# Attention start: first 512 keys and queries transferred ahead of the rest, with fewer and moved memsets

### Which function is being tuned?

```python
# four layers on x[1, 2048, 512]; xn = layernorm(x)
x = x + L0_attn(xn) + L0_ffn(xn)   # running sum of k*v, gated; weights looked up in a table
x = x + L1_attn(xn) + L1_ffn(xn)   # 8 heads of 16, causal softmax
x = x + L2_attn(xn) + L2_ffn(xn)   # length-1 attention; 64 experts, top 4
x = x + L3_attn(xn) + L3_ffn(xn)   # 16 heads of 32, causal; and 16 heads with one shared key and value
# the softmax attention of layers 1 and 3:
scores = einsum('bhqd,bhkd->bhqk', Q, K) * scale
scores = where(causal, scores, -inf)
out = einsum('bhqk,bhkd->bhqd', softmax(scores), V)
```

### Which lines change?

The keys and queries of the first group are fetched in this order: the first 512 columns of `kst`, the queries of block one, the first 512 columns of `kf`, the other 1536 columns of `kst`, the queries of block two, the other columns of `kf`, and then the output weights (before: first the output weights, all of `kst`, the queries of block one, all of `kf`, the queries of block two). Block one waits for the first parts alone. In layer 3 the memset of `kf` is gone, and SyncE waits for no memset. In layer 1 VectorE keeps the memset of `kf`, and GpSimd does those of `qst` and `kst`. Eight more pieces of block two (2 * TPB, TPB = 4) come before the first step, in both layers.

```diff
-    per_step, done = [], turn_item[0] + 1
+    per_step, done = [], turn_item[0] + 1 + 2 * TPB
     ahead = done
...
+        kst_first, kf_first = tally("kst_first"), tally("kf_first")
...
-        NREADY = 2 if whole else 3
+        NREADY = 1 if whole else 3
...
-                def fetch_keys_halves(u):
+                def fetch_keys_halves(u, cols=slice(0, T), tl=None):
...
-                            src = k_p[which, q.n * G * dh:(q.n + 1) * G * dh, :].rearrange("(g d) t -> d g t", g=G)
-                            sp.dma_start(kst[dst, q.keys, :, :], src).then_inc(kst_in[q.keys].sem, 16)
-
-                def fetch_keys(u):
+                            src = k_p[which, q.n * G * dh:(q.n + 1) * G * dh, cols].rearrange("(g d) t -> d g t", g=G)
+                            sp.dma_start(kst[dst, q.keys, :, cols], src).then_inc(tl.sem, 16)
+
+                def fetch_keys(u, cols=slice(0, T), tl=None):
...
-                sp.wait_ge(ready.sem, NREADY)
+                if not whole:
+                    sp.wait_ge(ready.sem, NREADY)
+                fetch_keys_halves(0, slice(0, TB), kst_first)
+                fetch_queries(0)
+                fetch_keys(0, slice(0, TB), kf_first)
+                fetch_keys_halves(0, slice(TB, T))
+                fetch(1)
+                fetch_keys(0, slice(TB, T))
                 load(sp, core, finish.pairs)
-                fetch(0)
-                fetch(1)
...
-                        pe.wait_ge(kst_in[keys].sem, kst_loads(u, keys))
+                        if b == 0:
+                            pe.wait_ge(kst_first.sem, 64)
+                        else:
+                            pe.wait_ge(kst_in[keys].sem, kst_loads(u, keys))
...
-                        pe.wait_ge(kf_in[keys].sem, kf_loads(u, keys))
+                        if b == 0:
+                            pe.wait_ge(kf_first.sem, 16 * (1 if whole else G))
+                        else:
+                            pe.wait_ge(kf_in[keys].sem, kf_loads(u, keys))
...
             def _(pool):
+                if not whole:
+                    pool.memset(qst[64:128, :, :, :], 0.0).then_inc(ready.sem, 1)
+                    pool.memset(kst[64:128, :, :, :], 0.0).then_inc(ready.sem, 1)
...
-                dve.memset(kf[:, :, :], 1.0).then_inc(ready.sem, 1)
                 if whole:
                     dve.memset(ones_b[:, :], 1.0).then_inc(ready.sem, 1)
                 else:
-                    dve.memset(kst[64:128, :, :, :], 0.0).then_inc(ready.sem, 1)
-                    dve.memset(qst[64:128, :, :, :], 0.0).then_inc(ready.sem, 1)
+                    dve.memset(kf[:, :, :], 1.0).then_inc(ready.sem, 1)
```

More of the change, by code:

```diff
@@ L920, in _ @@
             def _(sp):
-                def fetch_keys_halves(u):
+                def fetch_keys_halves(u, cols=slice(0, T), tl=None):
                     q = quads[u]
-                    k_p = sources[q.source][3]
+                    k_p, tl = sources[q.source][3], tl or kst_in[q.keys]
                     for n, which in enumerate((0, 1, 0, 1)):
@@ L926, in fetch_keys_halves @@
                         if q.shared:
-                            sp.dma_start(kst[dst, q.keys, 0, :], k_p[which, :, :]).then_inc(kst_in[q.keys].sem, 16)
+                            sp.dma_start(kst[dst, q.keys, 0, cols], k_p[which, :, cols]).then_inc(tl.sem, 16)
                         else:
-                            src = k_p[which, q.n * G * dh:(q.n + 1) * G * dh, :].rearrange("(g d) t -> d g t", g=G)
-                            sp.dma_start(kst[dst, q.keys, :, :], src).then_inc(kst_in[q.keys].sem, 16)
-                def fetch_keys(u):
+                            src = k_p[which, q.n * G * dh:(q.n + 1) * G * dh, cols].rearrange("(g d) t -> d g t", g=G)
+                            sp.dma_start(kst[dst, q.keys, :, cols], src).then_inc(tl.sem, 16)
+                def fetch_keys(u, cols=slice(0, T), tl=None):
                     q = quads[u]
-                    k_f = sources[q.source][2]
+                    k_f, tl = sources[q.source][2], tl or kf_in[q.keys]
                     if whole and not q.shared:
-                        sp.dma_start(kf[:, q.keys, :], k_f[q.n * P:(q.n + 1) * P, :]).then_inc(kf_in[q.keys].sem, 16)
+                        sp.dma_start(kf[:, q.keys, cols], k_f[q.n * P:(q.n + 1) * P, cols]).then_inc(tl.sem, 16)
                         return
@@ L939, in fetch_keys @@
                         h = 0 if q.shared else G * q.n + g
-                        sp.dma_start(kf[32 * g:32 * g + dh, q.keys, :], k_f[h * dh:(h + 1) * dh, :])\
-                          .then_inc(kf_in[q.keys].sem, 16)
+                        sp.dma_start(kf[32 * g:32 * g + dh, q.keys, cols], k_f[h * dh:(h + 1) * dh, cols])\
+                          .then_inc(tl.sem, 16)
                 def fetch_queries(b):
```

### What does the profiler show before the change?

The page is one execution under the profiler, slowest core; times in us unless marked ns, Lnnn a source line. Parts: engine busy times, 40 slices in busy tenths (PEclk is TensorE's granted clock), DMA queues, the critical chain, the costliest instruction groups (busy, mean ns, idle before and its releaser), DMA issues. The chain is left out here.

```text
span 4396.8 us, 50673 instructions
## 1 busy us (share of the span) xinstructions
PE 3981.4 (91%) x19844; PEld 1667.9 (38%) x19844; DVE 2066.8 (47%) x3984; ACT 1321.2 (30%) x1895; POOL 299.4 (7%) x336
## 2 busy tenths in 40 slices
PE   7999998899987987999989279987899999999998
PEld 3444443344432323444467234432233333333333
DVE  6765501212216724222122455546666666677661
ACT  5556600111102541111022012211334444444442
POOL 1100000000000111122100511000000000000000
PEclk8999999999996967999999689997999999999999
DMA  6010101000003002000199632222111110001001
GB/s 249 12 54 20 33 10 74 38 15 14 15 0 55 20 8 90 25 21 15 51 334 343 188 117 81 67 87 55 46 40 45 35 30 26 21 17 25 21 4 39
DMA packets 130903, 268.10 MB, mean 61 GB/s; under 512 B 19508, under 2 KB 62132, under 8 KB 128272
## 3 DMA queue, kind: packets, MB, share of 16 engines
q1 hardware_dynamic: 107024, 216.16, 15.5%
q0 software_dynamic: 12288, 28.21, 2.2%
q10 hardware_dynamic: 11392, 20.98, 1.3%
HBM read 181.57 MB, written 89.06 MB: 62 GB/s over the span
## 5 line engine op out<-in xcount | busy, mean ns | idle before, releaser
L1128 DVE TENSOR_REDUCE part_max<-ps 128x1 f32<-128x512 f32 (+2 forms) x1600 | 898.0, 603 | 485.8 <-PE ps L1021 479.1
L1109 ACT ACTIVATE expT<-ps 128x1024 f32<-128x1024 f32 (+3 forms) x800 | 673.0, 893 | 974.6 <-PE ps L1056 820.9
L1021 PE MATMUL ps<-kst,qst 128*128 128x512 bf16 (+4 forms) x1600 | 483.4, 365 | 41.3 <-DVE part_max L1128 39.3
L1050 PE MATMUL ps<-qf,kf 32*128 32x512 f32 (+6 forms) x3200 | 425.6, 603 | 21.7 <-ACT expT L1109 9.8
L286 PE MATMUL ps<-xn,wf 128*128 128x512 f32 x832 | 361.2, 596 | 10.7 <-DVE wf L1468 10.7
L286 PE MATMUL ps<-xn_all,w_ring 128*128 128x512 f32 (+1 forms) x704 | 303.8, 594 | 2.8 <-PEq L496 2.8
L1070 PE MATMUL ps<-expT,ones 128*32 128x512 f32 (+3 forms) x2560 | 293.2, 530 | 0.0
L419 ACT ACTIVATE cand<-bit,table,step 128x256 f32<-128x256 int32 x528 | 265.9, 587 | 30.3 <-DVE bit L435 30.3
L286 PE MATMUL ps<-xn_all,wa 128*128 128x512 f32 x512 | 231.0, 613 | 30.4 <-DVE qg L598 19.1
L1021 PEld LDWEIGHTS ps<-kst,qst 128*128 128x128 bf16 (+1 forms) x1600 | 134.9, 99 | 302.4 <-DVE part_max L1128 232.0
L286 PEld LDWEIGHTS ps<-xn,wf 128*128 128x128 f32 x832 | 158.8, 191 | 209.6 <-issue 198.7
(11 more groups left out here) (259 smaller groups left out, 4360.3 us busy)
## 6 DMA issues: line engine op xcount, KB each, us to landing
w_exp<-in_L_we SPq DMA_DIRECT2D x64, 768.0 KB, 5.3
slots_x<-zero SPq DMA_DIRECT2D x4, 4096.0 KB, 27.0
xe<-slots_x SPq DMA_DIRECT2D x64, 256.0 KB, 7.7
slots_y<-ye ACTq DMA_DIRECT2D x64, 256.0 KB, 6.5
qst<-q_p SPq DMA_DIRECT2D x128, 128.0 KB, 3.1
q_p<-halves SPq DMA_DIRECT2D x36, 256.0 KB, 2.8
idx<-in_L_idx SPq DMA_DIRECT2D x66, 128.0 KB, 2.0
wf<-in_L_wq SPq DMA_DIRECT2D x3, 2816.0 KB, 16.8
```

The source lines that it names most:

```text
L1021: pe.matmul(k.ps[:, bank, 0:width], qst[0:K_M, b % 2, g, i * P:(i + 1) * P], kst[0:K_M, keys, 0 if quads[u].shared else g, c * TB:c * TB + ...
L1050: m = pe.matmul(k.ps[:, g, cols], kf[at:at + K_S, keys, j * P:(j + 1) * P], qf[at:at + K_S, slot, cols], start=not diagonal, stop=not whol ...
L1109: act.activation(expT[:, s % 2, heads, span(s)], k.ps[:, heads, span(s)], ACT.Exp, scale=scale).then_inc(exp_done.sem, 1)
L1128: dve.tensor_reduce(part_max[:, b % 2, TPB * g + i, c:c + 1], k.ps[:, bank, 0:width], X_AXIS, ALU.max).then_inc(max_emptied.sem, 1)
```

### How fast was the old version?

| what | value |
|---|---|
| time, median of 3 runs | 4394.33 us (4389.24 to 4395.66) |
| the profiled execution | 4398.62 us, span 4396.8 us |
| PE busy (TensorE matmul) | 3981.4 us, 91% |
| DVE busy (VectorE) | 2066.8 us, 47% |
| ACT busy (ScalarE) | 1321.2 us, 30% |
| POOL busy (GpSimd) | 299.4 us, 7% |
| granted TensorE clock, mean | 0.942 of full speed |

### What was predicted before the run?

TensorE is busy over 95% of layer 3's attention once it runs, so an earlier start goes almost whole into the end. Layer 3's 14 us and layer 1's 8 us sum to 22 us less: 4372 us, range 4361 to 4384.

### Did it help?

Run time stayed within half a per cent, down by 0.36%.

The changed kernel takes 4374.77 us (median of 7 runs, 4367.7 to 4381.35), the kernel before 4390.57 us beside it (7 runs, 4382.83 to 4395.66). The ratio is 0.9964, 95% interval 0.9951 to 0.9977: 15.8 us less by the medians, 10 to 22 us by the interval.

The account below looks back on a forecast made before the run.

Parts of the forecast that it names:

- 4 us for layer 3: Layer 3's first steps: the eight moved pieces, 0.7 us each, fit in the maxima's wait and take about 4 us off.
- First piece of layer 3, 14 us earlier: Start of layer 3's attention: issuing near 2953.3, 1 MB at about 205 GB/s plus 2.5 us latency, first piece near 2961.
- The give-back of 4 us in layer 3: Layer 3: the maxima's store stands behind the remaining keys and weights, 5.5 MB on the same queue, costing about 4 us.
- GpSimd's memsets in layer 1, taken as 1 us gained: Layer 1's start: GpSimd's two memsets end 5 us sooner as 32-bit words or 3 us later as 16-bit; +1 us taken.
- Layer 1, 8 us net: Layer 1's start: 5.5 us from the first piece, +1 us memsets, 3 us moved pieces, 2 us back to the queue.
- the forecast's 5.5 + 1: Layer 1's first piece: 7 us after the memsets instead of 12.6, 5.5 us less, plus 1 us from GpSimd's memsets.
- 2 us for the queue: Layer 1's start: the queue takes 2 us of the gain back.
- TensorE's clock: Both layers' starts, only in the slower case (4400 us, chance 0.02): half clock lasts as much longer as TensorE starts earlier.
- 14 us for layer 3: Layer 3's net gain: first piece 14 us earlier, about 4 us given back, about 4 us from the moved pieces.
- 10 us left of the earlier start: Layer 3: what remains of the 14 us earlier first piece after about 4 us for the maxima's store.

Follow-up runs that it names:

- the keys in three parts: The changed kernel with the remaining 1536 columns of kst split, 512 ahead of block two's queries and 1024 behind them: 4372.23 us, ratio 0.9959.

### Why was the prediction right on the time, and where its steps failed?

The forecast was 4372 us (4361 to 4384), 22 us less; measured were 4374.8 us, 15.8 less by the medians and 10 to 22 by the interval. The time lies in the range and the direction is right. That the time is only 2.8 us off is in part luck: the gain was 6.2 us smaller than forecast, and the kernel before took 4390.6 us in seven runs, 3.8 less than in the three from which the forecast was counted. The terms of the sum missed too, in opposite directions, as told below.

The main cause of the gain is that layer 3's attention gets through its first two score steps earlier: counted from the last addition to `v_all`, its third exp starts at 55.8 us where it started at 72.2, and those 16.4 us are still there at the last exp (1361.3 against 1377.6). In layer 1 only 4.0 us are gained. Three things share the 16.4 us, 5.9, 4.1 and 6.4 us when they are added in the order below.

- **The order of transfers, 5.9 us.** With the new order alone, in the kernel before, the third exp stands at 66.3 us, and the kernel took 10.3 us less (ratio 0.9977, 0.9965 to 0.9989). Beside the other two parts the order brings little: with the old order put back into the changed kernel layer 3's third exp was only 3.2 us later, and the kernel took 4366.4 us, 8.4 less than with the new order. The intervals overlap (0.9929 to 0.9967 against 0.9951 to 0.9977), so I claim only that the new order adds no gain there that can be measured.
- **Earlier issue, 4.1 us.** Without the memset and SyncE's wait for it, the transfers of layer 3 begin 1.0 us after that addition, before at 5.5 us. With this beside the new order the third exp stands at 62.2 us. The time doesn't show this part: the new order with the memset changes took 4381.8 us, without them 4380.6. In layer 1 the same edit costs 2.2 us at the fourth exp, and the rest is within the noise.
- **Eight pieces ahead of the first step, 6.4 us.** A piece is a bf16 product whose row maxima VectorE takes, at 0.7 us each; ahead of the first step the eight are done while the first scores wait for their maxima. Put back between the steps they cost 6.4 us at layer 3's third exp and 7.0 us of the time (4381.8 us, an interval that overlaps the changed kernel's); moved alone, in the kernel before, they took 8.7 us off it (ratio 0.9979, 0.9969 to 0.9988). The first two steps then take 20.2 us, as in the changed kernel, and before they took 28.2. The forecast took 4 us for layer 3: they were under-sized.

Step by step:

- **First piece of layer 3, 14 us earlier: right.** It was 14.7 us earlier; 205 GB/s for the first 1 MB, with the latency, was a good measure.
- **The give-back of 4 us in layer 3: wrong in its mechanism and too small.** The maxima are the row maxima of the bf16 products, which make a round trip through DRAM ahead of the first score. The forecast let the maxima's store stand behind the other keys and the weights on the queue. In the changed kernel the store was quick (1.4 us to the loads behind it), because an earlier wait had let the queue drain: block two's first piece stood 5.4 us for its queries, which lay behind the other 1536 columns of keys. Of 14.7 us 8.45 were left at the first score, 6.3 were given back, 0.9 of them to the moved pieces. With 1 MB of those keys put behind the queries the wait went, and the store took 7.3 us instead, with no gain at the first exp (35.7 us against 35.6): the forecast's mechanism is real, but it stood behind the other. With those keys, the rest of `kf` and the weights issued behind the maxima both were gone, the first exp came at 30.4 us and the kernel took 4356.4 us. The Trainium skill, page "DMA: Bandwidth & Descriptors", section "Queues, rings and completion order", says that on each DMA engine "descriptors are consumed in ring order". By that rule a small transfer waits for the bytes ahead of it on its queue, and these runs agree, with 7.3 us against 1.4 for the same store.
- **GpSimd's memsets in layer 1, taken as 1 us gained: wrong.** I priced both widths, 5 us sooner or 3 us later, and took +1, the mean of the two. It was the 16-bit form: 13.75 us for 16384 elements, where VectorE wrote the same bytes as 8192 words in 6.88. The transfers began 2.0 us later than before (18.3 against 16.2 us after the last addition to `x`).
- **Layer 1, 8 us net: wrong by half.** The first piece was 5.0 us earlier, close to the forecast's 5.5 + 1. But block two waited 5.6 us for its queries, where I took 2 us for the queue, and the first exp was 0.6 us later than before. Only the moved pieces are left: the fourth exp is 4.0 us earlier than before. Moved alone they brought 3.2 us there, and put back they cost 5.0.
- **TensorE's clock: not in the sum.** In layer 1 the changed kernel's clock rises, falls back and stays at half for 17 us. With the old order put back it rises once and stays, and the same 37 steps take 122.9 us instead of 128.1. Those 5.2 us explain most of why that kernel's last exp of layer 1 comes 5.5 us earlier.
- **The total fits better than its steps, and that is luck.** The forecast had 8 us for layer 1, where the traces show 4, and 14 us for layer 3, where they show 16.4. Within layer 3 it had 10 us left of the earlier start, where 8.45 were left, and 4 us from the moved pieces, where the first two steps were 8.0 us shorter.

What stays open: whether the second stretch of half clock belongs to the change's timing or falls by chance from one execution to the next, since each kernel was seen in one trace. The kernel before, the order alone, the pieces alone and the keys in three parts have it too. With the old order put back and with the late keys behind the maxima it is missing, and with the pieces put back it lasts some 5.5 us. The mean granted clock of every run shows that the clock does differ between executions of one kernel, and the time with it: three runs of the changed kernel at 0.943 took 4378.7 to 4381.4 us, two at 0.946 took 4367.7 and 4369.5. It shows too that the kernel with the old order put back ran at the higher clock in most of its runs (0.946 to 0.949, against 0.943 to 0.946), so there chance alone is unlikely; in which stage each run gained it isn't shown. The profiled execution of the changed kernel is its fastest, at 0.946, which is part of why the pair of traces differs by more than the medians.

### What carries over to other kernels?

When a stage starts with transfers, list for each block what must have landed, and issue exactly in that order, small round trips included; moving only the first consumer's bytes ahead passes the wait on to the second consumer (14.7 us won at the first piece, 8.45 left at the first score; with the late bytes behind the maxima's round trip the first exp is 13.7 us earlier, at 30.36 us instead of 44.02, the missing memset included). With the pieces ahead and the memset gone in all three, that order took 4356.4 us, the old one 4366.4 and the one of this change 4374.8. Work that another engine paces is worth moving into a wait that exists anyway: one line for eight pieces gave 8.7 us alone. Before a memset is given to an idle engine, ask whether it writes the same number of elements there.

### What did the runs show of the hardware that I had not expected?

- **A zero memset costs by elements, and the two engines were given different numbers of them.** VectorE wrote the padding of `kst` as 64x8192 uint32 in 6.88 us, GpSimd as 64x16384 bf16 in 13.75 us, both 0.84 ns an element. On GpSimd 128 elements took 202 ns as bf16 and 204 ns as f32. The Trainium skill, page "VectorE: DVE Perf Modes", section "Zero memsets can be issued as uint32 (trn2)", says that a memset takes one cycle an element whatever the type, and that the 32-bit form pays for zeros on the Vector engine. The rows agree for VectorE, where 4096 elements of f32 took 3.47 us, 0.85 ns an element as for uint32; for GpSimd they show the same price, with the zeros of `kst` written as bf16.
- **The clock can fall back after it has risen, with TensorE full.** In the changed kernel's layer 1 the granted clock averaged 0.81 for 5.5 us, in which TensorE was busy for 4.42, then was 0.50 for 17.0 us with TensorE busy for 17.0. Layer 3 shows a short fall too: with the old order put back the clock averaged 0.71 for 8 us there and then 0.50 for 4 us. The Trainium skill, page "TensorE: Matmul & The Clock Gate", section "Part 1: The HAM clock gate (the "warmup" mystery)", has the low clock as the default that activity lifts, and says that the point of the rise differs from run to run. The traces agree in that the clock stands at 0.50 when the first piece of an attention starts, after a wait of 8.8 us or more; that a full engine holds the low level for 17 us is what I had not expected.
- **Unchanged code moved by 10 us.** The stretch between the two attentions took from 1299.6 to 1309.5 us in eight traces of kernels that are alike there. A change of 5 us can't be read from the spans of two profiles; counted from marks just ahead of the changed code it can: the first piece of layer 3 came 8.72 to 8.88 us after its mark in the four traces whose start there is alike.
